# A GPS graph layer on one core: the setup ahead of its main loop laid anew

**Trace summary.** One profiled execution on the slowest core, in us unless ns is written; L12 is line 12 of the kernel. 1 busy time (PEld: TensorE's weight loads), 2 busy tenths in 40 slices (PEclk: granted clock), 3 DMA queues, 4 the chain that ended last, 5 costly groups with the idle time before them and its releaser, 6 DMA issues.

```text
span 3471.2 us, 60187 instructions
## 1 busy us (share of the span) xinstructions
PE 2978.8 (86%) x17948; PEld 2616.7 (75%) x17948; DVE 2236.0 (64%) x5966; ACT 1001.9 (29%) x1702; POOL 2061.6 (59%) x2827
## 2 busy tenths in 40 slices
PE   0599996565769989999999999999999999999888
PEld 0477875555658878888887888878888888878778
DVE  4566666455557767777677776766767676767633
ACT  0433331000103333233333333333333333323244
POOL 1466666666566666666666666666666666666600
PEclk9999998678879999999999999999999999999999
DMA  7799987666668888787888878888887888878744
GB/s 179 246 295 294 297 290 234 204 190 201 204 206 267 256 261 266 239 274 244 264 258 258 267 241 266 254 260 255 260 265 247 263 256 268 266 239 274 228 151 144
DMA packets 638070, 852.74 MB, mean 246 GB/s; under 512 B 63579, under 2 KB 515497, under 8 KB 637607
## 3 DMA queue, kind: packets, MB, share of 16 engines
q1 hardware_dynamic: 495087, 536.50, 47.9%
q0 software_dynamic: 95776, 262.27, 26.2%
q10 hardware_dynamic: 46872, 50.02, 4.3%
HBM read 542.52 MB, written 314.58 MB: 247 GB/s over the span
## 4 chain that ended last, share of the span: by engine, by line
PE 58%; issue 13%; DVE 11%; DMA 6%; POOL 4%; another core or an unknown queue 4%; ACTq 2%; ACT 1%; DVEq 0%; SPq 0%; POOLq 0%; PEld 0%; PEldq 0%
PE PS L1850 57%; DMA steps<-normed_nodes,steps 5%; DVE steps L1433 4%; POOL steps L798 4%; DVE h_low L1096 1%; PE PS L1920 1%; DVE feed L1096 1%; DVE steps L1387 1%; ACTq L815 1%; DMA step_sums<-steps 0%; DVE feed L1764 0%; ACT feed L852 0%; DVE steps L1151 0%; POOL hold L796 0%
## 5 line engine op out<-in xcount | busy, mean ns | idle before, releaser
L798 POOL DMA_INDIRECT steps<-normed_nodes,steps x1968 | 1942.1, 987 | 1122.3 <-issue 566.5
L1433 DVE SCALAR_TENSOR_TENSOR steps<-steps,PS 128x256 f32<-128x256 f32 x1968 | 942.5, 479 | 839.7 <-PE PS L1850 478.7
L1850 PE MATMUL PS<-steps 128*128 128x128 f32 x7872 | 1201.3, 291 | 270.3 <-issue 107.1
L1850 PEld LDWEIGHTS PS<-steps 128*128 128x128 f32 x7872 | 1106.2, 203 | 369.3 <-issue 270.9
L1850 PE MATMUL PS<-bases_s,feed 128*128 128x256 f32 x1568 | 370.0, 379 | 2.3 <-issue 2.3
L986 ACT ACTIVATE feed<-PS,bnc 128x512 f32<-128x512 f32 (+1 forms) x416 | 307.4, 751 | 173.4 <-PE PS L1850 141.8
L1387 DVE TENSOR_TENSOR steps<-steps 128x512 f32<-128x512 f32 x495 | 330.0, 687 | 4.3
L1850 PEld LDWEIGHTS PS<-bases_s,feed 128*128 128x128 f32 x1568 | 286.6, 190 | 37.6 <-issue 3.1
L1850 PE MATMUL PS<-w_one,feed 128*128 128x256 f32 (+1 forms) x980 | 295.1, 433 | 2.2 <-issue 2.2
L985 ACT ACTIVATE h_high<-PS,bnc 128x512 fp32r<-128x512 f32 (+1 forms) x208 | 156.7, 753 | 453.1 <-PE PS L1850 313.3
L993 ACT COPY feed<-feed 128x1024 f32<-128x1024 f32 x98 | 205.4, 2096 | 198.0 <-DMA feed<-step_sums 169.2
(11 more groups left out here) (229 smaller groups left out, 2959.4 us busy)
## 6 DMA issues: line engine op xcount, KB each, us to landing
step_sums<-steps SPq DMA_DIRECT2D x492, 512.0 KB
split_in<-expert_split SPq DMA_DIRECT2D x104, 1024.0 KB
feed<-step_sums SPq DMA_DIRECT2D x392, 128.0 KB
steps<-step_types SPq DMA_DIRECT2D x126, 256.0 KB
steps<-normed_nodes,steps POOLq DMA_INDIRECT x1968
w_zero<-in_L_ffn_Wo_dram SPq DMA_DIRECT2D x52, 256.0 KB
w_one<-in_L_ffn_Wo_dram SPq DMA_DIRECT2D x52, 256.0 KB
mixbuf<-mix_hidden SPq DMA_DIRECT2D x50, 256.0 KB
```

The lines of the kernel that those rows point to most:

```text
L798: pool.indirect_dma_start(out=ring[:, k, :], out_offset=None, in_=xnD, in_offset=bass.IndirectOffsetOnAxis(ap=idxc[:, u, k:k + 1], axis=0) ...
L1433: dve.scalar_tensor_tensor(acc[:, k % ACCR, :], acc[:, (k - 1) % ACCR, :], keepc[:, k:k + 1], PS[:, a:a + C], ALU.mult, ALU.add).then_inc( ...
L1850: return pe.matmul(o, a, b, start=start, stop=stop)
```

**Timings so far.**

- median of the runs: 3474.31 us
- profiled execution, its own time: 3473.02 us
- its span: 3471.2 us
- TensorE busy: 2978.8 us (86%)
- VectorE busy: 2236.0 us (64%)
- GpSimd busy: 2061.6 us (59%)
- ScalarE busy: 1001.9 us (29%)
- first row gather held back until: 130.11 us

**Computes.**

```python
xn = _layernorm(x, axis=-1)
x = x + _L0_gnn_ref(xn, src, dst, edge_type_32, edge_weight1, bases, w_comp) \
      + _L0_mix_ref(xn[None], Wq, Wk, Wv, Wm, W1, W2, g1, b1, g2, b2)[0]
x = x + _L0_ffn_ref(_layernorm(x, axis=-1)[None], Wr, br, W1, b1, g1, be1, m1, v1, W2, ...)[0]
# _L0_gnn_ref:
weight = jnp.einsum('rb,bio->rio', w_comp, bases)          # 32 types from 8 bases
msg = jnp.einsum('ni,rio->nro', h, weight)[src, rel_type] * norm
return jax.nn.relu(jax.ops.segment_sum(msg, dst, num_segments=h.shape[0]))
# _L0_mix_ref: linear attention over all nodes, two norms; _L0_ffn_ref: 8 experts,
# each two layers with a batch norm  g * (h - m) * rsqrt(v + 0.001) + be  behind them
```

**Modification.** ScalarE loads group 0 of x at once and groups 1 to 3 behind `chk_in` reaching 32, that is when the destinations have landed. It then takes the root of group 0, norms and stores it, and only then hands over the weights. Behind these come root and norm of group 1, the roots of groups 2 and 3, and the norm of group 2. Group 3 is normed by VectorE (`ln_norm`, raising `ln_fit` once a tile) and stored by ScalarE. On VectorE the four splits of fields stand between and behind the last inverses and the norm. Its starting increments follow its first five memsets, and `fold_norms` moves from ahead of the loop into iteration 15, behind pair 6.

```diff
--- before.py
+++ after.py
@@ -812,10 +812,33 @@
             start_ahead(act, "act")
 
             for g in range(LG):
+                if g == 1:
+                    act.wait_ge(sem("chk_in"), 32)
                 act.dma_start(lnx[g][:, 0:LT, :], x[nodes_at(g), :].rearrange("(t p) n -> p t n", p=P)
                               ).then_inc(sem(f"ln_ld{g}"), 16)
             act.wait_ge(sem("dve_const"), 5)
             act.dma_start(lnx[LG - 1][0:LAST, LT, :], x[(TILES - 1) * P:NODES, :]).then_inc(sem(f"ln_ld{LG - 1}"), 16)
+
+            def tiles_of(g):
+                return range(g * LT, (g + 1) * LT + g // (LG - 1))
+
+            def root_group(g):
+                act.wait_ge(sem("ln_var"), g + 1)
+                ts = tiles_of(g)
+                act.activation(lnsq[:, ts[0]:ts[-1] + 1], lnv[:, ts[0]:ts[-1] + 1], ACT.Sqrt).then_inc(sem("ln_root"), 1)
+
+            def norm_group(g):
+                ts = tiles_of(g)
+                act.wait_ge(sem("ln_fit"), g + 1)
+                for t in ts:
+                    act.activation(lnx[g][:, t - ts[0], :], lnx[g][:, t - ts[0], :], ACT.Identity, bias=lnb[:, t:t + 1],
+                                   scale=lnw_[:, t:t + 1]).then_inc(sem("ln_n"), 1)
+                act.wait_ge(sem("ln_n"), ts[-1] + 1)
+                act.dma_start(xnD[nodes_at(g), :].rearrange("(t p) n -> p t n", p=P), lnx[g][:, 0:LT, :]
+                              ).then_inc(sem("ln_st"), 16)
+
+            root_group(0)
+            norm_group(0)
             for q in range(4):
                 act.dma_start(wblk[32 * q:32 * q + 32, BASES * q:BASES * (q + 1)], w_comp).then_inc(sem("w_in"), 16)
             act.dma_start(wq_s, rows(Wq, KH)).then_inc(sem("w_in"), 16)
@@ -840,20 +863,14 @@
                 act.dma_start(bnrow[:, n, :], v.rearrange("e (k p) -> (e k) p", p=P)).then_inc(sem("bn_in"), 16)
 
 
-            def tiles_of(g):
-                return range(g * LT, (g + 1) * LT + g // (LG - 1))
-
-            for g in range(LG):
-                act.wait_ge(sem("ln_var"), g + 1)
-                ts = tiles_of(g)
-                act.activation(lnsq[:, ts[0]:ts[-1] + 1], lnv[:, ts[0]:ts[-1] + 1], ACT.Sqrt).then_inc(sem("ln_root"), 1)
-                act.wait_ge(sem("ln_fit"), g + 1)
-                for t in ts:
-                    act.activation(lnx[g][:, t - ts[0], :], lnx[g][:, t - ts[0], :], ACT.Identity, bias=lnb[:, t:t + 1],
-                                   scale=lnw_[:, t:t + 1]).then_inc(sem("ln_n"), 1)
-                act.wait_ge(sem("ln_n"), ts[-1] + 1)
-                act.dma_start(xnD[nodes_at(g), :].rearrange("(t p) n -> p t n", p=P), lnx[g][:, 0:LT, :]
-                              ).then_inc(sem("ln_st"), 16)
+            root_group(1)
+            norm_group(1)
+            root_group(2)
+            root_group(3)
+            norm_group(2)
+            act.wait_ge(sem("ln_fit"), LG + len(tiles_of(LG - 1)))
+            act.dma_start(xnD[nodes_at(LG - 1), :].rearrange("(t p) n -> p t n", p=P), lnx[LG - 1][:, 0:LT, :]
+                          ).then_inc(sem("ln_st"), 16)
             act.dma_start(xnD[(TILES - 1) * P:TILES * P, :], lnx[LG - 1][:, LT, :]).then_inc(sem("ln_st"), 16)
 
 
@@ -1115,13 +1132,12 @@
                     link(tt(y, y, u, ALU.mult))
                 return y
 
-            start_ahead(dve, "dve")
-
             dve.memset(chk_a[:, CHKN:CHKN + 1], FAR).then_inc(sem("dve_const"), 1)
             dve.memset(ident[:, :], 0.0).then_inc(sem("dve_const"), 1)
             dve.memset(fdst[:, :], FAR_DST).then_inc(sem("dve_const"), 1)
             dve.memset(wblk, 0.0).then_inc(sem("dve_const"), 1)
             dve.memset(lnx[LG - 1][:, LT, :], 0.0).then_inc(sem("dve_const"), 1)
+            start_ahead(dve, "dve")
             dve.memset(padc[:, 0:PADE], 0)
             dve.memset(padc[:, 2 * PADE:4 * PADE], 0)
             dve.memset(padc[:, PADE:2 * PADE], FAR).then_inc(sem("dve_const"), 1)
@@ -1335,14 +1351,24 @@
                 tt(fields[:, s, 1, :], ifld[:, s, 1, :], each(gbase[:, 1, s], P), ALU.subtract
                    ).then_inc(sem("fld_ready"), 1)
 
+            def ln_norm(g):
+                dve.wait_ge(sem("ln_fit"), g + 1)
+                ts = ln_tiles(g)
+                for t in ts:
+                    dve.tensor_scalar(lnx[g][:, t - ts[0], :], lnx[g][:, t - ts[0], :], lnw_[:, t:t + 1], lnb[:, t:t + 1],
+                                      ALU.mult, ALU.add).then_inc(sem("ln_fit"), 1)
+
             ln_stats(1)
             ln_stats(2)
             ln_inverse(1)
             ln_stats(3)
             ln_inverse(2)
+            split_fields(0)
             ln_inverse(3)
-            for q in range(4):
-                split_fields(q)
+            split_fields(1)
+            ln_norm(LG - 1)
+            split_fields(2)
+            split_fields(3)
 
             def fold_norms():
                 dve.wait_ge(sem("bn_in"), 160)
@@ -1401,7 +1427,8 @@
             link(dve.tensor_copy(high, wblk))
             tt(low, wblk, high.bitcast(F32), ALU.subtract).then_inc(sem("dve_const"), 1)
             dve.wait_ge(sem("table_cp"), LEAD + 4)
-            dve.wait_ge(sem("ln_n"), TILES)
+            dve.wait_ge(sem("ln_n"), (LG - 1) * LT)
+            dve.wait_ge(sem("ln_fit"), LG + len(ln_tiles(LG - 1)))
             indices(0, 0)
             indices(1, 1)
             rel_hot(0)
@@ -1418,7 +1445,6 @@
                 dve.wait_ge(sem(f"rels_out{q}"), 16)
             link(dve.memset(acc[:, ACCR - 1, :], 0.0))
             dve.sem_inc(sem("acc_done"), ALEAD)
-            fold_norms()
 
             def pair(it, p):
 
@@ -1495,6 +1521,8 @@
                         m1_k(t)
                     if p == 2:
                         split_low(it)
+                    if p == 6 and it == M1_ITS - 2:
+                        fold_norms()
 
 
             def last_steps():
```

**After the run.** The kernel now needs 0.63% less time.

The changed kernel takes 3450.68 us (median of four runs, 3449.5 to 3452.23) against 3471.32 us before (four runs): a ratio of 0.9937, 95% interval 0.9919 to 0.9956. The forecast was 3451. In a second session it takes 3453.28 us against 3477.26, a ratio of 0.9932 (0.9917 to 0.9948). So 20.6 us went in the first session and 24.0 in the second.

What follows compares the result with a forecast made beforehand. Setup delays the main loop: weight loads stand ahead of ScalarE's first root, which everybody waits for. Gains of 20.5 + 5.4 less 4.0 make 21.9 us off 3473.0, so 3451 us; range 3435 to 3470 for 8 in 10.

Steps and rivals of the forecast that it cites:

- Weights behind the first norm: Setup on ScalarE: weight issues leave the path to the first root; reciprocal moves from 52.66 to 32.1 us, gaining 20.5.
- the 17 us: Setup: forecast landing time of the destinations, moved about 4 us earlier, with group 0 of x still sharing.
- a landing at 9 us: Setup: optimistic end for the destinations, landing without any sharing; the weights' term would then be 28.5 us.
- lower end of 16.7 us: Setup: earliest destination landing if 125 rows ride five engines; the landing then stays between 16.7 and 19.6 us.
- The cover: Setup: moved weight loads end near 63 us, before group 1's root is wanted at 65.5; record gathers want records at 55.0.
- The chain to the third inverse: Setup, first reciprocal to third inverse: same instructions, 52.66 to 99.43 us before, with 3.5 us of aggregate idle left in.
- The rival in which it goes, and the last store gets shorter: Setup: aggregate idle and last-store wait, 3.5 us each, vanish too; 28.9 us gained, 3444 us; chance 0.13.
- Roots ahead, fourth norm on VectorE: End of setup, third inverse to last store: 18.92 us becomes 13.57, gaining 5.4, between 4.5 and 8.9.
- The folding: Batch norm folding: nothing won ahead of the loop, 4.0 us lost in iteration 15, between 0 and 7.8.
- The slower rival: Iterations 15 and 16: VectorE's and TensorE's long waits come a second time; 9.3 us slower, 3482 us; chance 0.10.

Runs made afterwards that it cites:

- the run with both edits: Changed kernel with destinations loaded in two transfers (112 and 13 rows) and the last store behind the eighth pair of table copies: 3432.82 us, 0.9905 of before.
- the tail as before: Changed kernel with group 3's root behind group 2's norm, group 3 normed by ScalarE, all splits behind the last inverse: 3461.37 us, 0.9954 of before.
- the yardstick: The changed kernel run again unedited in the second session, for comparison with the edited kernels: 3453.28 us, 0.9932 of before.
- the held ones: Changed kernel with GpSimd's last 8 record gathers held until the third inverse is done: one run, 3436.78 us against 3464.8 before.

**Why the prediction was right, point by point.**

**Weights behind the first norm: 20.5 forecast, 20.9 measured.** The sum is right and two of its pieces are not. The destinations landed at 14.6 us, not 17, and the hand-over of x behind them took 15.65 us (14.60 to 30.25), not 13.6; that the errors cancel is luck. The forecast had it that group 0 of x is enough to keep the destinations late. The four combinations of issue and wait show otherwise: 20.77 us with the late issue and all of x beside it (before), 15.82 with the late issue and the wait, 14.72 with the early issue and no wait, 14.34 with both. Either of the two was enough, and beside the early issue the wait only costs at the reciprocal: it stands at 31.54 us with the wait and at 29.45 without. The kernel with neither, and with the weights behind the first norm, was not run.

The reading of the earlier trace rows behind the 17 us does not hold. The packets of all queues from 9 to 18 us before:

```profile
DMA packets 2396, 1.93 MB, mean 215 GB/s; under 512 B 1041, under 2 KB 2295, under 8 KB 2396
```

Only 101 of them are over 2 KB. These are the rows of 6.4 KB, and they make up the 0.65 MB of SP's queue; the rest of its 1126 packets are mostly single words. So it is 101 rows against 1270 packets of x, and that two queues share packet for packet is not what the rows show. The landing at 14.6 us is also later than the rows themselves, by what the words behind them take.

While destinations move almost alone, 28.5% of the DMA engines are busy (the run with the increments ahead). The Trainium skill, "DMA: Bandwidth & Descriptors", section "Why a DMA increments its semaphore by 16 and not by 1", says that a DMA runs on the largest number up to 16 of engines that divides its outer dimension; for 125 rows that is five. The runs agree: five of 16 are 0.31, and with 112 and 13 rows the landing stands at 7.13 us instead of 14.3. What it ruled out, a landing at 9 us without sharing, stayed out for that shape; its lower end of 16.7 us for the landing did not hold.

**The cover.** It held. The weights' hand-over ended at 59.7 us (63 forecast), the root of group 1 was taken ahead of 65.5 us, and the record gathers started at 54.68 (55 forecast). That the records would be next in line showed in the run without the wait, and in two others whose record gathers wait for SP (the increments ahead, the split destinations). The slack is not safe: up to the root of group 1 the weights left 5 us in the changed kernel (60.31 us against 65.25), and none in the run with both edits.

**The chain to the third inverse.** It took 47.3 us (31.79 to 79.13) where it took 46.8 (52.66 to 99.43). The idle around the aggregates did not go; it grew by half a microsecond, with the last record gathers as its cause. The rival in which it goes, and the last store gets shorter, is out on both counts.

**Roots ahead, fourth norm on VectorE: 5.4 forecast, 3.4 measured** (15.5 us from 79.13 to 94.62, before 18.9), 4.5 between the two runs of the second session. Two sizes were off. The 13 norms took 4.28 us, 1.1 us less than the 13 times 411 ns of the loop's row. They are not faster than those of the loop:

```profile
L1358 DVE TENSOR_SCALAR feed<-feed,steps x13: 406/407/410, 82.9 to 86.7; 128x256 f32<-128x256 f32 x13
```

One lasts 407 ns here too (the three numbers are the shortest, median and longest in ns). But in a row they overlap: the next starts 0.32 us behind the one before ((4.28 - 0.41) / 12). The prediction took a duration for the distance between starts. The kernel before shows the same overlap on ScalarE, where 12 norms of 587 ns take 6.00 us. The Trainium skill, "VectorE: DVE Perf Modes", section "The perf-mode tier table (the rule you actually need)", gives an fp32 `tensor_scalar` within SBUF twice the base rate; the prediction's estimate from it was 3.7 us, and the trace lies between the two, nearer to that. The last store took 7.05 us instead of 3.90: the norms of groups 2 and 3 now end within 2 us of each other, so two stores of 1.5 MB stand ahead of it on ScalarE's queue. In the kernel before, and with the tail as before, the two stores were handed over 8.5 us apart and it took 3.9 to 4.0 us. With the store moved the first gather came 3.5 us earlier than the yardstick's, of the 5.9 us that the hand-over took there; then the landing of the stores is next.

**The folding: 4.0 us of loss forecast, 3.8 measured at the place, not resolved at the end.** Both places come out as forecast: nothing is won ahead of the loop, where VectorE would be idle for 7.91 us, and 3.8 us are lost in iteration 15. That a local loss in one iteration of 123 counts in full was assumed, and it isn't shown: the kernel with the folding in the loop and the one with it ahead take 0.9932 and 0.9935 of before, and a difference of 4 us could hide in the scatter.

**The sum.** 24.1 us at the loop's start less 4.0 would have been 20.1; measured are 20.6 and 24.0 us, with intervals of some 6 and 5 us to either side. That they lie so near the forecast of 21.9 is partly chance, since runs of the kernel before spread over 14 us, and they don't tell whether the 4.0 arrive. One bound of the forecast's own range is mis-added: a landing at 9 us gives 21.9 + 8.0 = 29.9, so 3443 us and not 3440. The slower rival, a second turn of the two long waits around iteration 15, did not come: VectorE's wait ahead of pair 6 is 15.83 us after 15.21, once, and TensorE's wait for VectorE behind it 11.56 us (at 575.73) after 12.20, once.

**What stays open.** By which resource the last gathers stop VectorE's small aggregates no run tells; that it is the gathers, the held ones show. What stretched ScalarE's hand-over of the weights in the run with both edits is open. And why the main loop of one kernel differs by tens of microseconds between runs.

**What to carry to other kernels.**

Weights that are wanted later don't belong ahead of an activation that everybody waits for on the same queue; that order alone was 22 of the 24 us. A small transfer behind large ones on one queue held its engine for 4 to 9 us here, so hand it over behind the engine's next work and look at what it blocks, not at its size. Price a run of like instructions by the distance between their starts, and not by the duration of one. A local loss in a loop need not be a loss of the whole: read it at the place, price both places of a moved piece, and don't look for 4 us in runs that spread over 15.

**What the runs showed that was not expected.**

- Gathers by GpSimd stop VectorE's small aggregates, and the profile shows no wait for them: 13 aggregates of 0.97 us stretch to 6 to 8 us while the last of 16 gathers are under way (those of group 2, beside the eighth and ninth, took 0.90 us), and their end follows the first gather by 22.5 us before (75.54 to 98.06), 23.0 after (54.68 to 77.7) and 22.8 with the split destinations (48.79 to 71.58), wherever that stands.
- A `tensor_scalar` of 128x256 lasts some 0.41 us in the setup and in the loop, and 13 in a row start 0.32 us apart.
- 128 KB handed over behind two stores of 1.5 MB held ScalarE for 3.9 to 9.2 us, and 0.3 to 1.3 us when it came 5 to 6 us later.
